# FFN operands turned in pairs: two f16 values as one fp32 word per TensorE transpose

## The chip, the cores and the metric

The kernel runs on the eight cores of one Trainium2 chip. Each core has five engines with queues of their own: TensorE (PE, its weight loads listed as PEld), VectorE (DVE), ScalarE (ACT), GpSimd (POOL) and SyncE (SP). The program is the same on all cores and each works on a batch element of its own; nothing passes between cores. The metric is the device time of the slowest core in microseconds.

## The reference

The input x has 8 batches of 8192 tokens with 1024 features. Two sublayers follow each other, each with a residual and a layer norm:

```python
x = x + _layernorm(_L0_attn_ref(_layernorm(x), Wqkv, bqkv, Wo, bo))
x = x + _layernorm(_L0_ffn_ref(_layernorm(x), w1, b1, w2, b2))
```

The attention is per token, over its 16 heads (16 by 16 scores). The FFN is a pair of quantized linear layers with a GELU between them:

```python
def act_quant(x):
    scale = 127.0 / jnp.clip(jnp.max(jnp.abs(x), axis=-1, keepdims=True), 1e-05)
    q = jnp.clip(jnp.round(x * scale), -128.0, 127.0) / scale
    return x + jax.lax.stop_gradient(q - x)

def weight_quant(w):
    scale = 1.0 / jnp.clip(jnp.mean(jnp.abs(w)), 1e-05)
    q = jnp.clip(jnp.round(w * scale), -1.0, 1.0) / scale
    return w + jax.lax.stop_gradient(q - w)

def bitlinear(x, w, b):
    xq = act_quant(rmsnorm(x))
    wq = weight_quant(w)
    return jnp.einsum('bsd,fd->bsf', xq, wq) + b
h = bitlinear(x, w1, b1)          # 1024 -> 4096
h = jax.nn.gelu(h, approximate=False)
return bitlinear(h, w2, b2)       # 4096 -> 1024
```

So activations are whole numbers from -127 to 127 times a scale per token, and weights are -1, 0 or 1 times one scale.

## The kernel before

A core takes its 8192 tokens in 64 tiles of 128. The kernel has two stages, and each engine has a program with its order written out by hand; engines wait for each other by counted semaphores only.

The **attention stage** (0 to about 1070 us) runs over the tiles with QKV projection, scores, softmax and the product with V, and writes its result to a scratch in DRAM. Beside it ScalarE prepares the FFN weights: it loads w1 and w2 in pieces of 128 rows by 1024 columns (`load_w` with `w_src`, on ScalarE's DMA queue, once to sum the magnitudes and once to quantize), turns them into -1, 0, 1 as fp8 and writes them to a scratch. Rows of w1T and w2T are input features, that is the contraction index. At the stage's end the two fp8 weight matrices are loaded to stay: `w1` [128, 8, 4096] and `w2` [128, 32, 1024], where the second index is the tile of 128 contraction rows.

The **FFN stage** is a software pipeline with one iteration per tile. In iteration `it` TensorE does, in this order: the output projection pY of tile y = it+1 (16 matmuls of 512 columns); then eight chunks, each with 8 matmuls of the first layer into pH (tile b = it) and 8 of the second into pF (tile c = it-2); behind chunks 3 to 6 (counted from 0) a block of eight transposes of `gq` (tile q = it-1); and at the end one block for `uq` (tile y). These five blocks turn the quantized activations so that features lie on the partitions:

- `uq` [128, 1024] and `gq` [128, 4096] are f16. VectorE makes them by scaling and adding 1536 (`MAGIC`), which leaves the rounded whole number in the low bits of an f16 value (`u_quant`, `g_quant`).
- `turn_u` and `turn_g` transpose eight pieces of 128 by 128 into the one PSUM bank `pG`. The piece is the stationary operand, so each transpose has a weight load of its own, and the identity `idh` is the moving one.
- ScalarE subtracts 1536 and writes bf16 to `uT` or `gT` (`evac_u` L603, `evac_g` L610), 1024 values per partition and block.

`pG` is a single buffer. A block waits until the one before it has been evicted (semaphore gXE), and an eviction waits for its block (gX) and for the matmuls that read the buffer it overwrites. ScalarE's order in an iteration is: GELU of chunks 0 to 2, `abs_z` of tile y, GELU 3, eviction 1, GELU 4, eviction 2, and so on, then `evac_u` and one long Square over `hb`. VectorE's order is: `f_evac`, `y_add` (yb L764, which waits for pY), `g_quant`, then the evictions of pH (`hb` L821) with `out_row`, `z_row`, `z_stats`, `u_quant` between them. GpSimd computes the powers for the norms. SP issues the loads of x and of the attention result, and the stores of the output.

## Time and profile before

| what | value |
|---|---|
| median of two timed runs | 3279.04 us (3277.31 to 3280.78) |
| the profiled execution, its own time | 3280.34 us |
| its span, slowest core | 3278.8 us (cores 3265.0 to 3278.8) |
| TensorE busy | 2955.5 us (90%), 20295 matmuls |
| TensorE weight loads | 1439.9 us (44%) |
| VectorE busy | 2374.3 us (72%) |
| ScalarE busy | 1632.1 us (50%) |
| GpSimd busy | 416.9 us (13%) |
| DMA | 268.16 MB, mean 82 GB/s |

The busy time is the union of an engine's instructions. The matmuls of TensorE overlap in the record, so a matmul of 512 columns has a recorded length of 0.38 us, while the next one starts 0.2157 us after it; how long a run of matmuls takes is read from the starts. A share of the whole span mixes two stages with different limits; the tables of stretches keep them apart.

### The profile page before, as it was taken

To read this page: it belongs to the slowest core of one execution; us is meant where nothing else is said; L and a number is where in the kernel's file an instruction comes from. 1 tells how busy PE (TensorE), PEld (TensorE's weight loads), DVE (VectorE), ACT (ScalarE), POOL (GpSimd) and SP (SyncE) were. 2 spreads that over 40 slices of the span, in tenths; PEclk is the share of its full clock that TensorE was granted. 3 is DMA by queue.
4 is the path that set the end of the run, shared out by engine and by line. 5 is a ranking of instruction groups with operands and counts; after the bars stand their busy time and mean duration, and the time that the engine had idled before them with its cause. 6 is when DMAs were issued, how large, how long until landed. Compare 5 with 4: busy or idle time off the path is not lost.

```text
span 3278.8 us, 58427 instructions; the slowest of 8 cores (3265.0 to 3278.8 us)
## 1 busy us (share of the span) xinstructions
PE 2955.5 (90%) x20295; PEld 1439.9 (44%) x20482; DVE 2374.3 (72%) x4042; ACT 1632.1 (50%) x1922; POOL 416.9 (13%) x1096
## 2 busy tenths in 40 slices
PE   4888888888871799999999999999999999999997
PEld 2444444444430344444444444444444444444443
DVE  2577777667663677778787777877778787777874
ACT  2677777877850344443444444344444444444342
POOL 3111111111000111111111111111111111111110
PEclk9999999999995899999999999999999999999999
DMA  9776766666546111111111111111111111111100
GB/s 145 184 197 186 197 159 180 171 170 180 158 128 186 30 42 33 45 37 36 46 33 48 33 42 40 35 47 33 47 35 40 42 34 48 33 45 37 36 23 26
DMA packets 283810, 268.16 MB, mean 82 GB/s; under 512 B 216064, under 2 KB 230400, under 8 KB 281088
## 3 DMA queue, kind: packets, MB, share of 16 engines
q1 hardware_dynamic: 230992, 148.47, 15.9%
q10 hardware_dynamic: 27648, 75.51, 7.9%
q0 software_dynamic: 24880, 40.42, 6.2%
q8 instruction: 169, 2.77, 0.4%
q14 instruction: 121, 0.99, 0.1%
HBM read 197.21 MB, written 75.50 MB: 83 GB/s over the span
## 4 chain that ended last, share of the span: by engine, by line
PE 43%; DVE 34%; issue 12%; ACT 6%; DMA 3%; DVEq 1%; POOL 0%; SPq 0%; ACTq 0%; POOLq 0%
PE pF L498 11%; PE pH L485 10%; PE pj L370 8%; PE pY L470 7%; DVE gq L843 4%; DVE pT L698 3%; DVE hb L821 3%; PE pG L458 3%; DVE yb L764 2%; DVE zb L785 2%; DVE fb L775 2%; DMA xs<-x 2%; ACT gT L610 2%; DVE bnz L790 1%; DVE bny L766 1%
## 5 line engine op out<-in xcount | busy, mean ns | idle before, releaser
L485 PE MATMUL pH<-w,uT 128*128 128x512 fp8e4 x4096 | 968.7, 380 | 5.7 <-DVE hb L821 4.2
L498 PE MATMUL pF<-w,gT 128*128 128x512 fp8e4 x4096 | 966.0, 379 | 3.6 <-DVE fb L752 3.6
L627 ACT ACTIVATE hb<-hb 128x512 f32<-128x512 f32 x512 | 320.6, 626 | 1089.0 <-DVE hb L821 1088.9
L498 PEld LDWEIGHTS pF<-w,gT 128*128 128x128 bf16 x4096 | 400.5, 98 | 486.4 <-issue 4.5
L370 PE MATMUL pj<-tT,wq 128*128 128x512 bf16 x1924 | 475.9, 391 | 129.7 <-DVE vn L671 103.4
L821 DVE SCALAR_TENSOR_TENSOR hb<-pH,two,b1b 128x512 f32<-128x512 f32 x512 | 380.4, 743 | 283.2 <-PE pH L485 276.3
L485 PEld LDWEIGHTS pH<-w,uT 128*128 128x128 bf16 x4096 | 390.7, 98 | 431.3 <-issue 9.4
L826 DVE TENSOR_REDUCE gm<-hb 128x1 f32<-128x512 f32 x512 | 346.5, 677 | 17.8 <-ACT hb L627 17.8
L370 PEld LDWEIGHTS pj<-tT,wq 128*128 128x128 bf16 x2048 | 188.8, 100 | 341.7 <-issue 153.9
L610 ACT ACTIVATE gT<-pG,mmag 128x1024 bf16<-128x1024 f16 x256 | 282.9, 1105 | 82.0 <-PE pG L458 82.0
L470 PE MATMUL pY<-wo,ol 128*128 128x512 bf16 x961 | 224.2, 387 | 23.5 <-DMA ol<-oscr 20.2
L381 PE MATMUL pj<-wq,tT 128*128 128x512 bf16 x1024 | 233.3, 379 | 2.8 <-ACT kT L525 1.9
L635 ACT ACTIVATE gsq<-hb 128x4096 bf16<-128x4096 f32 x64 | 230.9, 3608 | 0.1
L698 DVE STREAM_TRANSPOSE pT<-pn 32x512 bf16<-32x512 bf16 x256 | 179.9, 703 | 14.4 <-DVE pn L692 11.6
L458 PE MATMUL pG<-idh,gq 128*128 128x128 f16 x2048 | 156.8, 220 | 26.9 <-ACT gT L610 26.9
L458 PEld LDWEIGHTS pG<-idh,gq 128*128 128x128 f16 x2048 | 132.3, 98 | 101.8 <-issue 56.4
L708 DVE CAST oT<-pO 128x512 bf16<-128x512 f32 x128 | 82.5, 686 | 123.0 <-PE pO L409 123.0
L339 POOL TENSOR_SCALAR pts<-two 128x1 f32<-128x1 f32 x64 | 12.3, 192 | 1169.4 <-ACT gsq L635 1169.4
L843 DVE TENSOR_SCALAR gq<-hb,sv 128x4096 f16<-128x4096 f32 x64 | 150.6, 2353 | 11.6 <-DVE sv L839 11.5
L470 PEld LDWEIGHTS pY<-wo,ol 128*128 128x128 bf16 x1024 | 99.1, 99 | 130.8 <-issue 28.9
L381 PEld LDWEIGHTS pj<-wq,tT 128*128 128x128 bf16 x1024 | 99.2, 98 | 126.5 <-issue 8.6
L524 ACT ACTIVATE kT<-pj,bqk_sb 64x512 bf16<-64x512 f32 x128 | 87.9, 687 | 100.8 <-PE pj L370 99.3
(97 smaller groups left out, 2865.9 us busy)
## 6 DMA issues: line engine op xcount, KB each, us to landing
wst<-w1T ACTq DMA_DIRECT2D x64, 512.0 KB, 4.9
wst<-w2T ACTq DMA_DIRECT2D x64, 512.0 KB, 4.8
xb<-x SPq DMA_DIRECT2D x64, 512.0 KB
out<-fb SPq DMA_DIRECT2D x64, 512.0 KB
xs<-x POOLq DMA_DIRECT2D x120, 256.0 KB, 5.1
vscr<-vn SPq DMA_DIRECT2D x128, 128.0 KB, 2.5
vh<-vscr SPq DMA_DIRECT2D x128, 128.0 KB, 5.5
oscr<-oT SPq DMA_DIRECT2D x16, 1024.0 KB, 9.2
```

The source lines that it names most:

```text
L370: ins = t.matmul(pj[:, n % 3, :], wq[:, et, 128 * k:128 * k + 128], tT[st % 2][:, et, :], start=(et == 0), stop=(et == 7))
L381: ins = t.matmul(pj[:, n % 3, :], tT[st % 2][:, et, 128 * i:128 * i + 128], wq[:, et, 2 * E + 512 * half:2 * E + 512 * half + 512], start= ...
L458: ins = t.transpose(pG[:, k, :], gq[:, k0:k0 + 128], idh[:])
L470: ins = t.matmul(pY[:, 512 * half:512 * half + 512], ol[y % 3][:, et, :], wo[:, et, 512 * half:512 * half + 512], start=(et == 0), stop=(e ...
L485: ins = t.matmul(pH[:, n % 3, :], uT[b % 2][:, et, :], w1[:, et, 512 * ch:512 * ch + 512], start=(et == 0), stop=(et == 7))
L498: ins = t.matmul(pF[:, 512 * half:512 * half + 512], gT[c % 2][:, kt, :], w2[:, kt, 512 * half:512 * half + 512], start=(kt == 0), stop=(k ...
L610: s.activation(gT[q % 2][:, 8 * part:8 * part + 8, :], pG[:], ACT.Identity, bias=mmag[:, 0:1]).then_inc(SM["gXE"], 1)
L627: s.activation(hb[:, 512 * c:512 * c + 512], hb[:, 512 * c:512 * c + 512], ACT.Gelu).then_inc(SM["gE"], 1)
L698: ins = v.transpose(pT[32 * j:32 * j + 32, :, 32 * j:32 * j + 32], pn[32 * j:32 * j + 32])
L821: v.scalar_tensor_tensor(hb[:, 512 * c:512 * c + 512], pH[:, n % 3, :], k1[b % 2][:, 0:1], b1b[:, 512 * c:512 * c + 512], ALU.mult, ALU.ad ...
L826: own.done(v.tensor_reduce(gm[:, c:c + 1], hb[:, 512 * c:512 * c + 512], AX, ALU.max, apply_absolute_value=True))
L843: v.tensor_scalar(gq[:], hb[:], gca[:, 0:1], MAGIC, ALU.mult, ALU.add).then_inc(SM["gR"], 1)
```

## The change

A 128 by 256 piece of f16 values is read as a 128 by 128 piece of fp32 words, each word holding the values of an even feature and of the odd one behind it. One fp32 transpose turns 128 words, so a block has four transposes in place of eight, and `pG` holds [128, 4, 128] fp32, in the same bank. After it, partition p of piece k has for each token q the pair of the features 256k + 2p and 256k + 2p + 1. The eviction reads the bank as f16 again, in its order in memory, and writes the even feature of the pair to one tile of 128 contraction rows and the odd one to the next, 128 elements (256 bytes) further on. So the contraction tiles hold features in another order than before, and `w_src` loads the rows of w1 and w2 in that order: rows r0, r0+2, ... r0+254 instead of 128 neighbours. The sums are over the same products. The identity is fp32 instead of f16.

```diff
@@ -59,7 +59,7 @@
     dqm = ext("qmask", [8, 128], BF16)
     dkm = ext("kmask", [8, 128], BF16)
     did = ext("ident", [128, 128], BF16)
-    dih = ext("ident16", [128, 128], F16)
+    dih = ext("identf", [128, 128])
     dout = nc.dram_tensor("out", [s_len, E], F32, kind="ExternalOutput").ap()
     vscr = nc.dram_tensor("vscr", [nt, 2, 64, E], BF16, kind="Internal").ap()
     oscr = nc.dram_tensor("oscr", [nst, 128, 8, 16, 32], BF16, kind="Internal").ap()
@@ -73,7 +73,7 @@
         ones = tile(ctx, "ones", [128, 128])
         nhalf = tile(ctx, "nhalf", [128, 4])
         idb = tile(ctx, "idb", [128, 128], BF16)
-        idh = tile(ctx, "idh", [128, 128], F16)
+        idf = tile(ctx, "idf", [128, 128])
         mmag = tile(ctx, "mmag", [128, 1])
         m192 = tile(ctx, "m192", [128, 1])
         p192 = tile(ctx, "p192", [128, 1])
@@ -150,7 +150,7 @@
         with ExitStack() as pb:
             pY = pb.enter_context(nc.psum_tensor("pY", [128, E], F32))
             pH = pb.enter_context(nc.psum_tensor("pH", [128, 3, 512], F32))
-            pG = pb.enter_context(nc.psum_tensor("pG", [128, 8, 128], F16))
+            pG = pb.enter_context(nc.psum_tensor("pG", [128, 4, 128], F32))
             pF = pb.enter_context(nc.psum_tensor("pF", [128, E], F32))
 
         names = ["wqL%d" % i for i in range(6)]
@@ -171,9 +171,11 @@
             return 4 * min(max(it - 1, 0), nt) + min(max(it + 1, 0), nt)
 
         def w_src(q):
+            a = q // 4 if q < 32 else q - 32
+            r0 = 256 * (a // 2) + a % 2
             if q < 32:
-                return dw1[128 * (q // 4):128 * (q // 4) + 128, 1024 * (q % 4):1024 * (q % 4) + 1024]
-            return dw2[128 * (q - 32):128 * (q - 32) + 128, :]
+                return dw1[r0:r0 + 255:2, 1024 * (q % 4):1024 * (q % 4) + 1024]
+            return dw2[r0:r0 + 255:2, :]
 
         def w_dst(q):
             if q < 32:
@@ -206,7 +208,7 @@
                 for p in range(2):
                     sp.dma_start(out=xs[T][64 * p:64 * p + 64, :], in_=x_pair(T)[p]).then_inc(SM["xF%d" % T], 16)
             sp.dma_start(out=idb[:], in_=did).then_inc(SM["idL"], 16)
-            sp.dma_start(out=idh[:], in_=dih).then_inc(SM["idL"], 16)
+            sp.dma_start(out=idf[:], in_=dih).then_inc(SM["idL"], 16)
             sp.dma_start(out=bqk[:], in_=dbqk).then_inc(SM["cL"], 16)
             sp.dma_start(out=bvb[:], in_=dbv.partition_broadcast(128)).then_inc(SM["cL"], 16)
             for s in range(nt + LAG_O):
@@ -445,17 +447,17 @@
                 t.wait_ge(SM["uR"], y + 1)
                 if fill[0]:
                     t.wait_ge(SM["gXE"], fill[0])
-                for k in range(8):
-                    ins = t.transpose(pG[:, k, :], uq[:, 128 * k:128 * k + 128], idh[:])
+                for k in range(4):
+                    ins = t.transpose(pG[:, k, :], uq[:, 256 * k:256 * k + 256].bitcast(F32), idf[:])
                 ins.then_inc(SM["gX"], 1)
                 fill[0] += 1
 
             def turn_g(q, part):
                 t.wait_ge(SM["gR"], q + 1)
                 t.wait_ge(SM["gXE"], fill[0])
-                for k in range(8):
-                    k0 = 1024 * part + 128 * k
-                    ins = t.transpose(pG[:, k, :], gq[:, k0:k0 + 128], idh[:])
+                for k in range(4):
+                    k0 = 1024 * part + 256 * k
+                    ins = t.transpose(pG[:, k, :], gq[:, k0:k0 + 256].bitcast(F32), idf[:])
                 ins.then_inc(SM["gX"], 1)
                 fill[0] += 1
 
@@ -595,19 +597,20 @@
             s.wait_ge(SM["avR"], nt)
             s.wait_ge(SM["oF"], 16 * nst)
             fill = [0]
+            pairs = pG[:].bitcast(F16).rearrange("p k (q e) -> p k q e", e=2)
 
             def evac_u(y):
                 s.wait_ge(SM["gX"], fill[0] + 1)
                 if y >= 2:
                     s.wait_ge(SM["hR"], 8 * (y - 1))
-                s.activation(uT[y % 2][:], pG[:], ACT.Identity, bias=mmag[:, 0:1]).then_inc(SM["gXE"], 1)
+                s.activation(uT[y % 2][:].rearrange("p (k e) q -> p k q e", e=2), pairs, ACT.Identity, bias=mmag[:, 0:1]).then_inc(SM["gXE"], 1)
                 fill[0] += 1
 
             def evac_g(q, part):
                 s.wait_ge(SM["gX"], fill[0] + 1)
                 if q >= 2:
                     s.wait_ge(SM["fR"], q - 1)
-                s.activation(gT[q % 2][:, 8 * part:8 * part + 8, :], pG[:], ACT.Identity,
+                s.activation(gT[q % 2][:, 8 * part:8 * part + 8, :].rearrange("p (k e) q -> p k q e", e=2), pairs, ACT.Identity,
                              bias=mmag[:, 0:1]).then_inc(SM["gXE"], 1)
                 fill[0] += 1
 
@@ -896,7 +899,7 @@
     bqkv = f(bqkv)
     return dict(
         wqT=f(np.asarray(Wqkv).T), bqk=f(bqkv[:2 * E].reshape(16, 128).T), bv=f(bqkv[2 * E:].reshape(1, -1)),
-        ident=np.eye(128, dtype=ml_dtypes.bfloat16), ident16=np.eye(128, dtype=np.float16),
+        ident=np.eye(128, dtype=ml_dtypes.bfloat16), identf=np.eye(128, dtype=np.float32),
         woT=f(np.asarray(Wo).T), bo=f(bo).reshape(1, -1), w1T=f(np.asarray(w1).T), b1=f(b1).reshape(1, -1),
         w2T=f(np.asarray(w2).T), b2=f(b2).reshape(1, -1), qmask=qm, kmask=km)
```

## Rows read from the trace of the kernel before

**Rows 1.** The page's slices: TensorE's busy tenths in 40 equal parts of the span.
```profile
PE   4888888888871799999999999999999999999997
```

**Rows 2.** Stretches: us from:to, length, busy us by engine (count), clock, DMA share, GB/s.
```profile
1200.00:3200.00 2000.00, 1972.48 (x10802) 959.22 (x10859) 1569.53 (x2717) 875.51 (x946) 261.79 (x767) 1.00 0.13 39
2011.87:2045.68 33.81, 33.42 (x183) 16.27 (x184) 26.56 (x47) 14.80 (x16) 4.43 (x13) 1.00 0.13 40
```

**Rows 3.** TensorE's timeline: start, length, operation, count, idle before it.
```profile
2003.41 0.61 PE L458 MATMUL pG<-idh,gq 128*128 128x128 f16 x8
2003.86 1.89 PE L485 MATMUL pH<-w,uT 128*128 128x512 fp8e4 x8
...
2007.31 0.61 PE L458 MATMUL pG<-idh,gq 128*128 128x128 f16 x8
...
2015.11 1.89 PE L485 MATMUL pH<-w,uT 128*128 128x512 fp8e4 x8
...
2033.33 0.61 PE L458 MATMUL pG<-idh,gq 128*128 128x128 f16 x8 [0.34 <-ACT gT L610]
```

**Rows 4.** Groups by line: busy us, mean ns, idle before and its releaser.
```profile
L458 PE MATMUL pG<-idh,gq 128*128 128x128 f16 x2048 | 156.8, 220 | 26.9 <-ACT gT L610 26.9
```

**Rows 5.** Waits: TensorE's from 1100 us on, VectorE's from 1200 to 3200 us.
```profile
PE pG L458 <- ACT gT L610: 26.9, 62, 2.7
...
DVE yb L764 <- PE pY L470: 31.0, 59, 0.9
```

**Rows 6.** The chain that ended last, in one iteration: start, length, what.
```profile
2015.45 1.24 DVE yb L764
...
2032.18 1.01 ACT gT L610
```

**Rows 7.** Weight loads of three lines: ns minimum/median/maximum, first and last start, shape.
```profile
L458 PEld LDWEIGHTS pG<-idh,gq x2048: 95/98/152, 1113.2 to 3244.2; 128*128 128x128 f16 x187
...
L409 PEld LDWEIGHTS pO<-pT,vh x1024: 106/110/178, 122.4 to 1032.9; 128*64 128x64 bf16 x171
...
L426 PEld LDWEIGHTS pO<-wtot,ones x2: 190/190/190, 468.5 to 468.7; 128*128 128x128 f32 x2
```

**Rows 8.** Timeline around the one fp32 matmul.
```profile
468.72 0.17 PE L426 MATMUL pO<-wtot,ones 128*128 128x2 f32 x1
468.72 0.19 PEld L426 LDWEIGHTS pO<-wtot,ones 128*128 128x128 f32 x1
...
468.75 0.25 PE L426 MATMUL pO<-wtot,ones 128*128 128x2 f32 x1
```

**Rows 9.** Timeline of the weight loads of the block that waited.
```profile
2033.30 0.46 PEld L458 LDWEIGHTS pG<-idh,gq 128*128 128x128 f16 x8 [0.80 <-issue]
```

**Rows 10.** ScalarE's groups, shapes apart.
```profile
L627 ACT ACTIVATE hb<-hb 128x512 f32<-128x512 f32 x512 | 320.6, 626 | 1089.0 <-DVE hb L821 1088.9
...
L635 ACT ACTIVATE gsq<-hb 128x4096 bf16<-128x4096 f32 x64 | 230.9, 3608 | 0.1
...
L524 ACT ACTIVATE kT<-pj,bqk_sb 64x512 bf16<-64x512 f32 x128 | 87.9, 687 | 100.8 <-PE pj L370 99.3
```

**Rows 11.** ScalarE's timeline: two evictions of one iteration.
```profile
2004.17 1.11 ACT L610 ACTIVATE gT<-pG,mmag 128x1024 bf16<-128x1024 f16 x1 [0.75 <-PE pG L458]
...
2011.97 1.11 ACT L603 ACTIVATE uT<-pG,mmag 128x1024 bf16<-128x1024 f16 x1 [0.73 <-PE pG L449]
```

**Rows 12.** DMA issues: queue, count, KB each, median us to landing.
```profile
wst<-w1T ACTq DMA_DIRECT2D x64, 512.0 KB, 4.9
wst<-w2T ACTq DMA_DIRECT2D x64, 512.0 KB, 4.8
...
idh<-ident SPq DMA_DIRECT2D x1, 32.0 KB, 17.7
```

**Rows 13.** Timeline of the first 27 us: the identity's issue, TensorE's first instruction.
```profile
6.90 0.50 SPq L209 DMA_DIRECT2D idh<-ident  x1
...
26.34 1.01 PE L349 MATMUL pX<-idb,tn 128*128 128x128 bf16 x8 [26.34 <-DVE tn L661]
```

## The prediction

> **What bounds the kernel now.** One execution spans 3278.8 us on the slowest core. I read the page's slices first [rows 1]: from slice 15 on, which is the FFN stage, TensorE shows 9 in every slice but the last. The next view is the table of stretches [rows 2]. In the 2000 us from 1200 to 3200 us TensorE is busy 1972 us (98.6%), VectorE 1570 and ScalarE 876, at clock 1.00, so this stage runs at 2.4 GHz and TensorE's own work is its bound to within 1.4%. One iteration (from one pY to the next, 2011.87 to 2045.68) takes 33.81 us; TensorE is busy 33.42 us of it.
>
> Then the timeline of TensorE over the iteration [rows 3]. Two chunks of eight 512-column matmuls take 3.45 us (2003.86 to 2007.31), 0.2157 each, and a block of eight f16 transposes takes 0.45 us (2003.41 to 2003.86), 0.0556 each. An iteration has 144 matmuls, 31.06 us, and five blocks, 2.23 us: 33.29 together. The transposes of gq are 2048 [rows 4], those of uq by the code a quarter as many: 2560 instructions, 320 blocks, 142 us of the run. That is all this change can touch on TensorE, and halving it is the ceiling: 71 us, 2.2%.
>
> The remaining half microsecond is a wait: the second block of an iteration (2033.33) starts 0.34 us late, released by the eviction of the first [rows 3]. The table of waits has it 62 times, 26.9 us, 0.43 each [rows 5]. The chain that ended last [rows 6] says what feeds it: the end of pY releases VectorE's yb (2015.45), then VectorE runs its statistics, g_quant, out_row, z_row and z_stats, ScalarE takes abs_z and a GELU and only then evicts block one (2032.18 to 2033.19). TensorE covers the same stretch with its own work and arrives 0.3 to 0.4 us earlier. So there are two loops of nearly one length, joined at pY's end and at block two.
>
> **The transposes, from eight per block to four.** The data is the stationary operand (the names read pG<-idh,gq: moving, then stationary). Each fp32 word carries two f16 values, so 128 words per transpose and four transposes per block. Columns streamed fall from 1024 to 512 per block. What I don't know is what one fp32 transpose costs, as the trace has none. Three groups of rows bound it.
> Loads first [rows 7]: the weight load of 128 f16 columns is recorded with 98 ns, of 64 bf16 columns 110, of 128 fp32 columns 190 (medians). Twice as many f16 columns load faster than half as many in L409, and the same number in fp32 takes 92 ns more: fp32 weights load plainly slower.
> Then when the matmul behind such a load gets going [rows 8]. The one fp32 matmul of the kernel (L426, 2 columns, at full clock) leaves two loads and two matmuls. The first load hides behind a matmul in flight. The second starts at 468.72, as the first matmul does, and the second matmul ends at 469.00, lasting 0.25 where the first lasts 0.17; if its own work is 0.17 too, it began in effect at 468.83. So an fp32 load holds its matmul up for about 0.11 us. For f16 [rows 3, 9] the load starts at 2033.30 and the matmul at 2033.33: 0.03.
> The moving side is the fp32 identity, 128 columns: at the f16 price 0.0556 us, at twice that 0.11, which still hides under the next load.
> Overlapped as the f16 ones are (the load of k+1 starts with matmul k), four fp32 transposes take 3 x 0.11 + 0.0556 = 0.386 us, against 0.445: 0.059 us less per block. With the identity streaming at half speed they take 0.44, no gain. The ends: if the load costs nothing, 4 x 0.0556 = 0.222 (0.222 less); if every transpose leaves two load-and-matmul pairs as L426 does, 8 x 0.11 = 0.88 (0.435 more). I take 0.386, because its load comes from the only fp32 row, and nothing forces a transpose, which adds no products, into two passes.
> The Trainium skill ("TensorE: Matmul & The Clock Gate", section Weight-path perf modes) says that the fast weight load is on for 128 weights when the input is not FP32. That speaks against this change, and the rows agree with it: 190 ns against 98. The same page (section Terms) calls the transpose mode 4x faster for FP32, which no row here shows; by it one pass and not several would be right.
>
> **What of that reaches the end.** Per iteration: block one saves 0.059, but block two waits for its eviction in any case, so the wait grows by 0.059 and nothing is gained. Block two begins on an idle array, so its first load is bare: 0.11 where f16 shows 0.03, +0.08, less 0.059: +0.02. Blocks three, four and the uq block save 3 x 0.059 = 0.177; their first loads hide behind a 0.2157 us matmul. Sum -0.157 us, over 62 iterations -9.7 us. VectorE's yb waits 31 us for pY in 59 iterations of the stretch [rows 5], so an earlier pY finds VectorE ready.
>
> **The evictions.** ScalarE still moves 1024 values per block out of one bank, read in their old order. Now it writes them alternately to two places 256 bytes apart. Its price is about 0.83 ns per element plus a fixed part [rows 10]: 626 ns for 512 elements, 3608 for 4096. The eviction of K (L524) writes runs of only two bf16 values to scattered places, and takes 687 ns for 512 from PSUM with a bias; adding 512 x 0.83 = 426 gives 1113 ns, which is what the contiguous eviction of 1024 takes (1.11 us) [rows 11]. So scattering costs nothing there. A run of one is not shown; I take zero extra. If there is an extra, cover differs by place: the evictions of blocks two, three and four end at the latest 2.0 us ahead of the next block (2004.17 + 1.11 = 5.28, next block 7.31), uT's ends 2.0 us before pH begins (2013.08 to 2015.11) [rows 3, 11]. Only block one's lies on the chain, and there each microsecond counts 62 times.
>
> **The rest, all at nothing.** The weight tiles take every second row. The row is 4 KB of contiguous memory as before; w1's rows are 16 KB apart already and land in 4.9 us, w2's are adjacent and land in 4.8 [rows 12], so spacing doesn't show, and the 128 loads on ScalarE's queue stay 128. If they did slow down, ScalarE would stand at wst in the attention stage by as much as each landed late, and its evictions of Q and K behind that. The identity grows from 32 to 64 KB; it is issued on SP's queue at 6.90 us and lands after 17.7, at 24.6, while TensorE starts at 26.34, released by VectorE's tn [rows 12, 13]: 1.7 us of cover. pG keeps its bank and its single buffer; no semaphore or wait is added, and nothing is moved past a queue.
>
> The profiled execution took 3280.34 us, 1.5 over its span and 1.3 over the median of the two timed runs. 3280.3 - 9.7 = 3270.6, and on the median 3269.3; I say 3270. Half-speed streaming would give about +5 us (0.08 x 62 on block two), 3285; a load of 0.09 instead of 0.11 gives 0.06 more per block, about 3259. So 3255 to 3290 is this case's own range.
>
> **Rivals.**
> *Two passes per transpose (slower).* For it: the only fp32 matmul in the trace is split. Against: it multiplies, and a transpose need not. Price: 0.88 per block, +0.435; five blocks +2.18 us, of which block one's vanishes in the wait of 0.43, plus 0.08 for the bare load: +1.83, x 62 = +113, and some 4 us in the first and last iterations: 3397. TensorE stays the bound, longer. It decides the sign by 2% once a transpose takes over about 0.19 us (65 us / 62 + 0.43 = 1.48 per iteration, 0.30 per block on 0.445, divided by four).
> *The split at eviction is dear.* The alternating write costs up to one more element time each: 1024 x 0.83 = 0.85 us. For it: no row shows runs of one. Against: L524. It hits block one's eviction and block two's start, 62 x 0.85 = +53, with my saving +43: 3323. Below 2% unless an eviction passes about 2.3 us. The Trainium skill ("SBUF — State Buffer", section Door 1) has a line of 16 bytes that wants two hits in a row or pays a penalty; L524's runs of two would just satisfy it and the new runs of one would not, so it is this rival.
> *The load is free.* Then 0.222 per block: four of five blocks count, 0.89 - 0.04 for VectorE's own path to yb, x 62 = 53, and up to 10 where iterations don't wait: 3217 to 3227. Against: the 190 ns.
>
> **How the numbers follow.** My case 0.57; two passes 0.20; dear eviction 0.12; free load 0.07; the rest (load and stream one after the other, 0.165 per transpose, about +44) 0.04. Without the two-pass case the others end between 3217 and 3325, which with the noise of the runs gives 3215 to 3335 and leaves out 2 in 10. Two per cent is 66 us, about what a measurement here can tell from no change. Faster by more needs nearly the whole ceiling: 0.02. Slower by more is the two-pass case and a bit of the dear eviction: 0.22. Within: 0.76.
>
> **What would show it.** pG groups with 1280 matmuls and 1280 loads; 2560 of each would mean two passes. Loads of about 190 ns. A block of 0.38 to 0.44 us from its first matmul to the next pH. The eviction at 1105 to 1115 ns. TensorE's wait for gT near 0.5 us, 62 times. The second block's matmul 0.11 behind its load. The attention stage unchanged. I'm wrong if the moving fp32 identity streams at a quarter of the speed, which no row excludes, or if the eviction grows. At a quarter, 4 x 4 x 0.0533 = 0.85 per block would look in time like two passes.

## The result, and the profile after

| | before | after |
|---|---|---|
| median | 3280.63 us | 4117.4 us (4083.9 to 4126.4) |
| ratio | | 1.2535, interval 1.2491 to 1.2580 |
| profiled execution, span | 3278.8 us | 4121.1 us |

The change makes the kernel 25% slower; 3270 us was forecast, within 3215 to 3335. The loss is in the FFN stage. In some executions, of whatever kernel, some cores are granted a lower clock for a while (ratios leave out those that it made clearly longer, and e2 is read in core 0, which it spared): in the profiled one after, core 0, which is read below, had 0.81 in the attention stage and lost some 40 us there, while cores 2 to 5 did not and span 4069 to 4077 us. So the change itself costs about 800 us: 12.4 in each of 62 iterations, and some 30 outside them.

The page after, its groups of instructions (line, engine, operation, count | busy us, mean ns | idle before and its releaser):

```profile
L613 ACT ACTIVATE gT<-pG,mmag 128x1024 bf16<-128x1024 f16 x256 | 1223.7, 4780 | 143.5 <-PE pG L460 143.5
...
L630 ACT ACTIVATE hb<-hb 128x512 f32<-128x512 f32 x512 | 395.0, 772 | 718.1 <-DVE hb L824 718.0
...
L460 PE MATMUL pG<-idf,gq 128*128 128x128 f32 x1024 | 186.6, 313 | 439.2 <-ACT gT L613 439.2
...
L606 ACT ACTIVATE uT<-pG,mmag 128x1024 bf16<-128x1024 f16 x64 | 307.2, 4801 | 37.5 <-PE pG L451 37.5
L460 PEld LDWEIGHTS pG<-idf,gq 128*128 128x128 f32 x1024 | 132.1, 159 | 534.3 <-issue 518.3
```

The first row is the answer. An eviction of 1024 values took 1.11 us before [rows 11] and takes 4.78 us now, 320 times. The GELU (L630) has the same work as before [rows 10], and its mean rose from 626 to 772 ns: those right behind an eviction take 0.92 (what that is worth is read under e4). TensorE has half as many transposes, one load and one matmul each, but its idle time before them rose from 26.9 us [rows 4] to 439.2.

Its waits between 1300 and 4000 us (total us, times, longest):

```profile
PE pG L460 <- ACT gT L613: 400.4, 141, 5.3
PE pH L487 <- ACT uT L606: 101.9, 58, 1.8
PE pG L451 <- ACT gT L613: 94.5, 58, 1.6
```

Before there was one wait per iteration in this place, 0.43 us [rows 5]. Now there are four. The timeline of TensorE over one iteration shows them in order (start, length, count, idle before):

```profile
2386.38 3.62 PE L472 MATMUL pY<-wo,ol 128*128 128x512 bf16 x16
2391.76 1.89 PE L487 MATMUL pH<-w,uT 128*128 128x512 fp8e4 x8 [1.76 <-ACT uT L606]
...
2405.57 0.60 PE L460 MATMUL pG<-idf,gq 128*128 128x128 f32 x4
...
2407.73 1.89 PE L500 MATMUL pF<-w,gT 128*128 128x512 fp8e4 x8
2414.53 1.09 PE L460 MATMUL pG<-idf,gq 128*128 128x128 f32 x4 [4.91 <-ACT gT L613]
2415.40 3.62 PE L487 MATMUL pH<-w,uT 128*128 128x512 fp8e4 x8
2418.82 2.03 PE L500 MATMUL pF<-w,gT 128*128 128x512 fp8e4 x8
2420.69 0.63 PE L460 MATMUL pG<-idf,gq 128*128 128x128 f32 x4
...
2426.41 0.63 PE L460 MATMUL pG<-idf,gq 128*128 128x128 f32 x4 [1.64 <-ACT gT L613]
...
2432.11 0.63 PE L451 MATMUL pG<-idf,uq 128*128 128x128 f32 x4 [1.63 <-ACT gT L613]
2432.58 3.62 PE L472 MATMUL pY<-wo,ol 128*128 128x512 bf16 x16
```

From pY to pY it is 46.20 us; it was 33.81 [rows 2]. The idle numbers are counted from a matmul's modelled end, so from the starts each wait is about 0.16 longer. The four waits are 1.93 + 5.07 + 1.80 + 1.78 = 10.58 us, against 0.50 for the one before: +10.1. Behind the long wait the eight matmuls at 2415.40 need 3.42 us to the next group where 1.73 is usual: 0.43 each is 512 columns at 1.2 GHz. From 2414.53 to 2420.69 it is 6.16 us for work that takes 3.93 at 2.4 GHz: +2.2. Together that is 12.3 of the 12.4.

And ScalarE in the same stretch:

```profile
2409.63 4.75 ACT L613 ACTIVATE gT<-pG,mmag 128x1024 bf16<-128x1024 f16 x1
...
2413.89 0.92 ACT L630 ACTIVATE hb<-hb 128x512 f32<-128x512 f32 x1
...
2415.76 4.78 ACT L613 ACTIVATE gT<-pG,mmag 128x1024 bf16<-128x1024 f16 x1 [0.96 <-PE pG L460]
...
2421.47 4.80 ACT L613 ACTIVATE gT<-pG,mmag 128x1024 bf16<-128x1024 f16 x1 [0.50 <-PE pG L460]
```

Block one is turned at 2405.57 and its eviction starts at 2409.63, behind abs_z and a GELU, as in [rows 6]. The same instructions lead up to it, 0.8 us later behind block one than before (4.06 us for 3.26; e9 shows why), and the 4.75 us come on top.

The third block (2420.69) shows no wait in this iteration, but that does not make the 2.2 us the clock's price. Block two's eviction ends at 2420.54, so at full clock TensorE would have arrived earlier and waited. Blocks held by a dear eviction alone stand 5.70 to 5.72 us apart (2420.69, 2426.41, 2432.11), these two 6.16. So of the 2.2 us, 1.8 are block two's eviction in any case, and the clock adds about 0.4: the slow transposes let that eviction start 1.23 us behind its block instead of 0.78.

What did not change: with cores 2 to 5, at the old clock, the attention stage takes as long as before; the weight rows in steps of two land in 4.6 and 5.0 us against 4.9 and 4.8 [rows 12].

### The profile page after: what moved, and what is told of

It reads as the page before. It is cut to its first block, busy times and chain, and to the rows that moved or that the text cites. A ratio compares the mean times of both kernels' runs of the same rounds, so it can differ in the third digit from the quotient of the medians.

```text
span 4121.1 us, 56054 instructions; the slowest of 8 cores (4069.4 to 4121.1 us)
## 1 busy us (share of the span) xinstructions
PE 3267.7 (79%) x19202; PEld 1508.5 (37%) x19202; DVE 2376.0 (58%) x4042; ACT 2761.5 (67%) x1922; POOL 541.0 (13%) x1096
## 4 chain that ended last, share of the span: by engine, by line
ACT 36%; PE 26%; DVE 18%; issue 15%; DMA 2%; POOL 1%; DVEq 1%; ACTq 1%; SPq 0%; POOLq 0%
ACT gT L613 25%; PE pj L372 10%; ACT gsq L638 6%; PE pj L383 4%; DVE gq L846 4%; PE pG L460 4%; PE pH L487 3%; PE pF L500 3%; DVE hb L824 2%; DVE zb L788 2%; DVE fb L778 2%; DVE pT L701 1%; DVE bnz L793 1%; ACT hb L630 1%; PE pG L451 1%
## 5 line engine op out<-in xcount | busy, mean ns | idle before, releaser
L613 ACT ACTIVATE gT<-pG,mmag 128x1024 bf16<-128x1024 f16 x256 | 1223.7, 4780 | 143.5 <-PE pG L460 143.5
L487 PE MATMUL pH<-w,uT 128*128 128x512 fp8e4 x4096 | 1059.6, 406 | 117.2 <-ACT uT L606 112.2
L630 ACT ACTIVATE hb<-hb 128x512 f32<-128x512 f32 x512 | 395.0, 772 | 718.1 <-DVE hb L824 718.0
L372 PE MATMUL pj<-tT,wq 128*128 128x512 bf16 x2048 | 575.8, 434 | 37.1 <-DVE vn L674 35.8
L460 PE MATMUL pG<-idf,gq 128*128 128x128 f32 x1024 | 186.6, 313 | 439.2 <-ACT gT L613 439.2
L606 ACT ACTIVATE uT<-pG,mmag 128x1024 bf16<-128x1024 f16 x64 | 307.2, 4801 | 37.5 <-PE pG L451 37.5
L460 PEld LDWEIGHTS pG<-idf,gq 128*128 128x128 f32 x1024 | 132.1, 159 | 534.3 <-issue 518.3
L383 PE MATMUL pj<-wq,tT 128*128 128x512 bf16 x1024 | 278.5, 434 | 4.0 <-ACT kT L527 3.9
L341 POOL TENSOR_SCALAR pts<-two 128x1 f32<-128x1 f32 x64 | 12.3, 192 | 2007.4 <-ACT gsq L638 2007.4
L526 ACT ACTIVATE qT<-pj,bqk_sb 64x512 bf16<-64x512 f32 x128 | 87.9, 687 | 127.9 <-PE pj L372 125.9
L324 POOL TENSOR_TENSOR two<-pts,nhalf 128x1 f32<-128x1 f32 x64 | 161.1, 2517 | 9.8 <-POOL pts L322 0.4
```

Of the source, the lines that this page charges most:

```text
L372: ins = t.matmul(pj[:, n % 3, :], wq[:, et, 128 * k:128 * k + 128], tT[st % 2][:, et, :], start=(et == 0), stop=(et == 7))
L383: ins = t.matmul(pj[:, n % 3, :], tT[st % 2][:, et, 128 * i:128 * i + 128], wq[:, et, 2 * E + 512 * half:2 * E + 512 * half + 512], start= ...
L460: ins = t.transpose(pG[:, k, :], gq[:, k0:k0 + 256].bitcast(F32), idf[:])
L487: ins = t.matmul(pH[:, n % 3, :], uT[b % 2][:, et, :], w1[:, et, 512 * ch:512 * ch + 512], start=(et == 0), stop=(et == 7))
L606: s.activation(uT[y % 2][:].rearrange("p (k e) q -> p k q e", e=2), pairs, ACT.Identity, bias=mmag[:, 0:1]).then_inc(SM["gXE"], 1)
L613: s.activation(gT[q % 2][:, 8 * part:8 * part + 8, :].rearrange("p (k e) q -> p k q e", e=2), pairs, ACT.Identity, bias=mmag[:, 0:1]).then ...
```

## The experiments

All edits are to the FFN stage. "The read-split kernel" is e2.

**e1: the change's eviction alone, on the old transposes.**

```diff
+pairs = pG[:].rearrange("p (k a) r -> p k (a r)", a=2).rearrange("p k (q e) -> p k q e", e=2)
-s.activation(gT[q % 2][:, 8 * part:8 * part + 8, :], pG[:], ...)
+s.activation(gT[q % 2][:, 8 * part:8 * part + 8, :].rearrange("p (k e) q -> p k q e", e=2), pairs, ...)
```

> The kernel before with its eight f16 transposes; only the eviction writes alternately to two places 256 bytes apart, reading in order as before. The features then stand in another order than the weight rows, so the output is another one; the work is the same. Theory W (the alternating write of single bf16 values costs ScalarE 4.7 us in place of 1.1 per block, and that alone is the loss): evictions 4.7 to 4.8 us, and the whole 4080 to 4140 us. Rival P (the fp32 transposes or what they leave in PSUM make the eviction or TensorE slow): evictions stay at 1.11 us, the whole 3270 to 3290 us.

Measured: 4079.3 us median, ratio 1.247 (1.241 to 1.254), and in its profile:

```profile
L611 ACT ACTIVATE gT<-pG,mmag 128x1024 bf16<-128x1024 f16 x256 | 1223.2, 4778 | 134.7 <-PE pG L458 134.7
```

The whole loss appears with eight f16 transposes per block. So the pair transposes and the fp32 bank have no part in it, and neither have the weight rows.

**e2: pairs kept, even and odd split by the read.**

```diff
-pairs = pG[:].bitcast(F16).rearrange("p k (q e) -> p k q e", e=2)
+pairs = pG[:].bitcast(F16).rearrange("p k (q e) -> p k e q", e=2)
-uT[y % 2][:].rearrange("p (k e) q -> p k q e", e=2)
+uT[y % 2][:].rearrange("p (k e) q -> p k e q", e=2)      # gT likewise
```

> The changed kernel, but the even and odd features are split on the reading side: the eviction reads every second f16 value of the bank and writes 128 in a row. Same tiles, same result. Theory W: evictions 1.1 us if a step of 4 bytes in PSUM is free, the whole 3260 to 3285 us, TensorE's blocks at 0.43 us against 0.445. Rival A (any eviction through a four-dimensional pattern, or any split, is slow): evictions stay over 4 us, the whole over 4000 us. Rival P: likewise over 4000 us.

Measured: ratio 0.9998 (0.9988 to 1.0009). Evictions take 1105 ns; no loss is left, nor any gain. Its TensorE in core 0 (timeline, then a group of weight loads):

```profile
2002.97 0.60 PE L460 MATMUL pG<-idf,gq 128*128 128x128 f32 x4
2003.41 1.89 PE L487 MATMUL pH<-w,uT 128*128 128x512 fp8e4 x8
...
2028.97 0.63 PE L460 MATMUL pG<-idf,gq 128*128 128x128 f32 x4 [0.35 <-ACT gT L613]
2029.44 1.89 PE L487 MATMUL pH<-w,uT 128*128 128x512 fp8e4 x8
```

```profile
L460 PEld LDWEIGHTS pG<-idf,gq 128*128 128x128 f32 x1024 | 123.6, 141 | 94.1 <-issue 57.1
```

Four fp32 transposes take 0.44 us (2002.97 to 2003.41), eight f16 ones 0.445: half the instructions, the same time. The block behind the wait takes 0.47, so its bare first load adds 0.03, not 0.11.

**e3: pairs left side by side, stationary operands loaded with a step of two.**

```diff
+tl[:].rearrange("p (k r) q -> p k (r q)", r=2)[:, k, e:256:2]     # as lhsT, for uT[:, et, :] and gT[:, kt, :]
```

> The changed kernel, but nothing is split at eviction: the bank is written as it stands, pairs side by side, and the matmuls of both layers load their stationary operand with a step of two elements. Theory W: evictions 1.1 us; the whole 3260 to 3285 us if the stepped weight load stays under the 0.2157 us of its matmul, which a load of 98 ns leaves room for; if the step makes loads longer than 0.21 us, 128 matmuls per iteration stretch and it is over 3400 us. Rival P: evictions stay over 4 us.

Measured: ratio 0.9995 (0.9983 to 1.0006). Loads of the step of two are recorded with 98 ns, as the contiguous ones. So there are two ways around the dear write, and neither gains.

**e4 and e5: single copies of 1024 values, each form by itself.** They run one after another behind the kernel's last work. A view of each line gives instruction, count, and minimum/median/maximum in ns.

> The kernel before, with single copies timed behind its last work, three times each: ScalarE copies 1024 f16 values of the bank to bf16 in SBUF in 15 forms (contiguous; single values alternating over 256, 64, 16 and 4 bytes; every second, fourth and eighth element in rising order; runs of two and of one over 1024 bytes; fp32 output; stepped and alternating reads; source in SBUF), and VectorE in three. The output rows are those of the kernel before. Theory W: 1.1 us contiguous, 4.7 to 4.8 us for alternation over 256 and 1024 bytes in single bf16 values, whatever the source; runs of two 1.1 to 1.3 us. Line theory (a new line of SBUF per element is what costs): alternation over 4 bytes and every second element stay cheap, alternation over 16 bytes and every eighth element in rising order are dear. Narrow-write theory (every 2-byte element that isn't followed by its neighbour in the same 4-byte word costs a read and a write back): every second element is as dear as alternation, alternation over 4 bytes too, and fp32 output at any distance costs 1.1 us. The GELU right behind an alternating write takes about 0.3 us more than behind a contiguous one, as in the trace after the change (0.92 against 0.63 us).

In this order: contiguous; alternating over 256, 16 and 4 bytes; every second element; every fourth; every eighth (512 values); pairs alternating over 1024 bytes; fp32 alternating over 512 bytes; read with a step of two:

```profile
L651 ACT ACTIVATE gT<-pG,mmag x6: 1114/1114/1115, 3268.9 to 3396.2; 128x1024 bf16<-128x1024 f16 x6
...
L654 ACT ACTIVATE gT<-pG,mmag x6: 4767/4770/4773, 3272.5 to 3410.7; 128x1024 bf16<-128x1024 f16 x6
...
L660 ACT ACTIVATE gT<-pG,mmag x3: 4794/4794/4794, 3301.7 to 3311.5; 128x1024 bf16<-128x1024 f16 x3
...
L663 ACT ACTIVATE gT<-pG,mmag x3: 1114/1114/1114, 3316.4 to 3318.8; 128x1024 bf16<-128x1024 f16 x3
...
L666 ACT ACTIVATE gT<-pG,mmag x3: 1394/1394/1394, 3320.0 to 3323.0; 128x1024 bf16<-128x1024 f16 x3
...
L669 ACT ACTIVATE gT<-pG,mmag x3: 2522/2523/2523, 3324.5 to 3329.7; 128x1024 bf16<-128x1024 f16 x3
...
L672 ACT ACTIVATE gT<-pG,mmag x3: 2522/2522/2522, 3332.3 to 3337.5; 128x512 bf16<-128x512 f16 x3
...
L675 ACT ACTIVATE gT<-pG,mmag x3: 1141/1141/1141, 3340.1 to 3342.6; 128x1024 bf16<-128x1024 f16 x3
...
L683 ACT ACTIVATE hb<-pG,mmag x3: 2021/2021/2021, 3358.4 to 3362.7; 128x1024 f32<-128x1024 f16 x3
...
L689 ACT ACTIVATE gT<-pG,mmag x3: 1114/1114/1114, 3368.4 to 3370.8; 128x1024 bf16<-128x1024 f16 x3
```

The alternation costs 4.77 to 4.80 us at each distance tried from 16 to 1024 bytes, and from SBUF as from PSUM (4.80). Over 4 bytes it is free. Reading the PSUM bank with a step or in alternation is free for ScalarE (1.114 us). Every fourth element for 1024 values and every eighth for 512 both touch 512 pieces of 16 bytes and both take 2522 ns: so the price goes by the piece of 16 bytes, (2522 - 250) / 512 = 4.44 ns (4.43 in the rule below), and 256 of them plus 250 give 1384, where every second element measured 1394. Pairs and fp32 values, which fill whole 4-byte words, cost 1.73 per change ((2021 - 250) / 1024). The eviction of K [rows 10] fits: 256 pairs, 256 x 1.73 + 250 = 693 ns, measured 687. Neither of the two rival theories alone does this: the narrow-write one fails at alternation over 4 bytes, and the line theory at pairs. That made a rule with numbers, which the second set was to break:

> A second set of single copies behind the kernel before, ten forms on ScalarE and four on VectorE. The first set fits a rule: each time the output moves to another 16-byte line ScalarE spends the longer of 0.83 ns per element and a fixed price, 4.43 ns if a 4-byte word of the line was written only in part and 1.73 ns if all its words were whole, plus 250 ns per instruction. By it: alternation over 8 bytes inside a line 1.11 us; pairs every 16 bytes 1.14; pairs starting at an odd element (each touches two words in part) 2.52; runs of four over 1024 bytes 1.11; four places in turn 4.79; fp32 every second element 1.14, every fourth 2.02; 256 elements alternating 1.38, in fp32 0.70. Rival (the price is per 2-byte element that stands alone, whatever line it is in): alternation over 8 bytes 4.8. Rival (the price is per change of line, whole words or not): pairs every 16 bytes 2.5. VectorE showed 4.67 for the alternation against 0.69; by the same rule runs of two take 1.1 or less, every second element 1.2 to 1.4, every fourth 2.3 to 2.5, fp32 alternating 1.8 to 2.1.

| form on ScalarE | by the rule, us | measured |
|---|---|---|
| alternating over 8 bytes | 1.11 | 1.114 |
| pairs every 16 bytes | 1.14 | 1.158 |
| pairs from an odd element | 2.52 | 2.523 |
| runs of four over 1024 bytes | 1.11 | 1.114 |
| four places in turn | 4.79 | 4.807 |
| fp32, every second / every fourth | 1.14 / 2.02 | 1.158 / 2.052 |
| 256 values alternating, bf16 / fp32 | 1.38 / 0.70 | 1.387 / 0.701 |

Its sharpest line is the pair that starts at an odd element: as many values and changes as the pairs above it, but both words written in part, and over twice the time. With it fall two further rivals, a price per 2-byte value that stands alone (alternation over 8 bytes would take 4.8 us) and one per change of piece, whole words or not (pairs every 16 bytes would take 2.5).

```profile
L657 ACT ACTIVATE gT<-pG,mmag x3: 1158/1158/1159, 3277.8 to 3280.3; 128x1024 bf16<-128x1024 f16 x3
...
L661 ACT ACTIVATE gT<-pG,mmag x3: 2522/2523/2523, 3281.5 to 3286.7; 128x1024 bf16<-128x1024 f16 x3
```

VectorE behaves alike: 690 ns contiguous, 4667 alternating, 1225 with the read-side split, 1037 for pairs over 1024 bytes, 1293 for every second, 2421 for every fourth element, 1918 for fp32 alternating. The GELU behind an alternating write took 0.92 us against 0.63, as in the kernel. That is no further cost. Its record begins 0.50 us before the write's ends (in the trace above 2413.89, against 2409.63 + 4.75 = 2414.38), where behind a contiguous write it is 0.10. From one copy to the next with two GELUs between them it is 6.01 us with alternating copies and 2.44 with contiguous ones: 3.57 more, and the copies alone differ by 3.66. The expectations of e8, e10 and e11 counted the 0.3 us as a cost.

**e6 and e7: what sets 0.109 us per fp32 transpose.** Each turns only half of the values, e6 half of the tokens and e7 half of the features.

```diff
-t.transpose(pG[:, k, :], gq[:, k0:k0 + 256].bitcast(F32), idf[:])
+t.transpose(pG[:, k, 0:64], gq[0:64, k0:k0 + 256].bitcast(F32), idf[0:64, 0:64])     # e6
+t.transpose(pG[0:64, k, :], gq[:, k0:k0 + 128].bitcast(F32), idf[:])                 # e7
```

> The kernel with the split on the reading side, but each fp32 transpose takes only the first 64 tokens: 64 columns of the identity move, the stationary operand keeps its 128 columns. The other 64 tokens of the bank stay stale, so half of the turned values are old ones; evictions and matmuls are as many and as large. It asks what sets 0.109 us per fp32 transpose. Stream theory (fp32 columns stream at half the rate, 128 x 2 / 2.4 GHz = 0.107): the block falls from 0.44 to about 0.22 us. Load theory (the fp32 weight load takes 0.107 and the stream hides under it): the block stays at 0.42 to 0.44. The whole changes by under 1% either way, 3230 to 3285 us.

> The same kernel, but each fp32 transpose takes only the first 64 words of its piece: 64 stationary columns, all 128 columns of the identity move. Half of the turned values are stale. Stream theory: the block stays at 0.43 to 0.44 us. Load theory: it falls to about 0.22 to 0.25. If both limits stand at the same 0.107, the block stays in both runs. The whole 3230 to 3285 us.

The timelines, e6 first and then e7:

```profile
2004.40 0.32 PEld L463 LDWEIGHTS pG<-idf,gq 64*128 64x128 f32 x4 [0.42 <-issue]
2004.40 0.46 PE L463 MATMUL pG<-idf,gq 64*128 64x64 f32 x4
```

```profile
2004.37 0.60 PE L463 MATMUL pG<-idf,gq 128*64 128x128 f32 x4
2004.81 1.89 PE L490 MATMUL pH<-w,uT 128*128 128x512 fp8e4 x8
```

Halving the load (e7) changes nothing: 0.44 per block, 0.109 per transpose. Halving the stream (e6) does: a matmul is recorded with 0.224 us, so the four start (0.46 - 0.224) / 3 = 0.079 apart. That points to the stream: 128 fp32 columns in 0.109 us, where f16 has 0.0556, are half the rate. It is not a clean proof, as e6 also halves the partitions of the data. And the fall stops at 0.079 and not at 0.055, so the block takes 0.39 us and not the 0.22 that the stream theory gave; the load of 128 fp32 columns or the smaller form (which also delays the block's start by 0.09) may set that, which stays open. As a whole e6 spans 3285 us and e7 3276.

**e8 to e11: which eviction costs what.** The read-split kernel, with the alternating write put back in some evictions:

```diff
-s.activation(..., pairs, ...)
+s.activation(..., pairs_w, ...)   # e8: part 0; e9: evac_u; e10: parts 1, 2, 3; e11: first 512 values of part 0
```

> The kernel with the split on the reading side, except the first of the four gT evictions of a tile, which writes alternately. Of the prediction's claim that only this eviction lies on the chain: it takes 3.67 us more, and the GELU behind it 0.3 more; 62 x 3.67 = 228, so 3505 us, and up to 3540 if TensorE's clock falls in the longer wait. If something else hides it, under 3400.

> The kernel with the split on the reading side, except that the eviction of uT writes alternately. It ended 2.0 us ahead of pH before, so of 3.67 us more 1.7 should show as TensorE's wait for uT, 63 times: +105 us, 3385 us. If ScalarE's later Square, and with it g_quant, moves the chain of VectorE as well, up to 3450. If the cover is complete, 3280.

> The kernel with the split on the reading side, except that the evictions of blocks two, three and four write alternately. The prediction held these to be covered by 2.0 us. Each takes 3.67 us more and the GELU behind it 0.3: if the cover of 2.0 us per block holds, about 1.9 us show per block, and three of them give 62 x 5.7 = 353, so 3630 us. If the cover were whole, 3280; if there were none, 62 x 3 x 3.96 = 737, 4015 us.

> The kernel with the split on the reading side; the eviction of block one is two instructions, the first 512 elements alternating (2.5 us by the single copies), the other 512 read with a step (0.68 us). Block one's path grows by 2.1 us in place of 3.67. If its price is the time alone, 62 x 2.1 = 130 and 3410 us. The run with all of block one alternating cost 369 us, 62 x 5.95 where the eviction and the GELU explain 3.96; the theory is that the other 2 us are TensorE at 1.2 GHz behind the long wait. If the wait of about 2.5 us here doesn't lower the granted clock, the cost is 2.1 to 2.3 per iteration, 3410 to 3420 us; if the surplus has another source and scales, 62 x 3.2 = 196, 3475 us.

Against 3277 us, the span of e3's slowest core (cores 0 to 3 of the read-split kernel span 3265 to 3275): e8 spans 3646 (+369), e9 3456 (+179), e10 3643 (+366), e11 3483 (+206). e8's wait from 1200 to 3500 us, and its timeline at one block two:

```profile
PE pG L460 <- ACT gT L615: 230.8, 57, 4.4
...
2031.29 1.09 PE L460 MATMUL pG<-idf,gq 128*128 128x128 f32 x4 [4.28 <-ACT gT L615]
2032.17 3.62 PE L487 MATMUL pH<-w,uT 128*128 128x512 fp8e4 x8
...
2037.58 0.60 PE L460 MATMUL pG<-idf,gq 128*128 128x128 f32 x4
```

In the mean the wait grows from 0.40 (e2: 23.7 us in 59) to 4.05, by 3.65, which is the eviction's 3.67 (the iteration shown waits 0.2 longer than most). Then TensorE runs at 1.2 GHz: 6.29 us from 2031.29 to 2037.58 where 3.92 is usual, in the mean of 48 iterations 6.14. So the waits are 62 x 3.65 = 226 us of the 369, and the clock is 62 x 2.22 = 138, over a third. I had expected 3505 us, 3540 with the clock, and had that price too low. e11 was to show a wait too short to bring the clock down, and that expectation failed:

```profile
2045.88 1.01 PE L460 MATMUL pG<-idf,gq 128*128 128x128 f32 x4 [2.18 <-ACT gT L617]
2046.68 3.24 PE L487 MATMUL pH<-w,uT 128*128 128x512 fp8e4 x8
```

A wait of 2.18 us is followed by slow matmuls here too, in 46 of the 52 iterations from 1260 to 3180 us (not at 2010.25, for one); its granted clock from 1200 to 3200 us is 0.96, e8's 0.93. The waits, 2.22 in the mean, explain 1.82 x 62 = 113 of its 206 us, and the stretch behind them, 5.41 in the mean against 3.92, another 92. In e9 and e10, whose waits are 1.6 to 1.9 us, the clock is 1.00 throughout that stretch.

e9, with uT's eviction dear, came out just above the upper end expected (3450) and has two waits:

```profile
PE pH L487 <- ACT uT L607: 102.8, 58, 1.9
PE pG L460 <- ACT gT L614: 73.0, 57, 1.6
```

The first is the one expected: 1.77 us each (1.93 from the starts). The second is 1.28 where the read-split kernel has 0.40, though block one's eviction is not dear here. Its cause stands in the timeline: uT's eviction delays the Square behind it (it starts 4.6 us after pY does, 1.1 before), GpSimd's power for g_quant follows the Square, and VectorE stands 3 us for it.

```profile
2020.06 0.19 POOL L341 TENSOR_SCALAR pts<-two 128x1 f32<-128x1 f32 x1 [21.79 <-ACT gsq L639]
...
2021.06 0.21 DVE L838 TENSOR_SCALAR sv<-sv,two 128x1 f32<-128x1 f32 x1 [3.01 <-POOL two L343]
```

That is the chain of [rows 6], joined at another place. Together 1.93 + 0.88 per iteration are 174 of the 179 us. e10's blocks stand 5.72 us apart where 3.90 was; 3 x 1.82 are 339 of the 366 us, and block two's wait stays at 0.40 in the mean. The cover of 2.0 us was right; the eviction outgrew it. Up to the next block's start it is 1.87, as that start comes 0.16 behind the eviction's end, and 3.67 - 1.87 is the 1.8.

e8, e9 and e10 add up to 914 us, 114 more than the 800 of the whole. Block two's wait does add up: from block one's start to block two's it is 4.40 us in most iterations of e2, and 8.96 in the whole, 3.65 (e8) and 0.88 (e9) more. What does not is the stretch from block two to block three. In the mean the slow clock lengthens it by 2.2 us in e8 and block two's eviction by 1.8 in e10; in e1 and in the change, where both act, it is 2.3 and 2.4 and not 4.0, as the matmuls crawl while the eviction runs. That is some 105 of the 114 us, and it says what the clock costs in the whole: not e8's 138 us, but some 0.5 to 0.6 per iteration, 30 to 40 us.

**e12 to e14: the one wait that the read-split kernel shows, removed.**

```diff
 for c in range(8):
+    if c == 3 and 0 <= q < nt:
+        evac_g(q, 0)
     if c == 3 and y < nt:
         abs_z()
     ...gelu(c)...
-    if 0 <= q < nt and 3 <= c < 7:
+    if 0 <= q < nt and 4 <= c < 7:
         evac_g(q, c - 3)
```

> The kernel with the split on the reading side, and ScalarE evicts block one ahead of abs_z and the GELU of chunk 3 rather than behind them. The wait at block two (0.35 us, 62 times, 27 us) should go. If nothing else is late next, 3255 us, 0.8% below the kernel before. If abs_z and the GELU, now 1.1 us later, hold up VectorE (u_quant or the maxima), the wait comes back at the uq block or at pY, and it stays within 3275 to 3300 us.

> The kernel before, with its f16 transposes, and only ScalarE's order changed: block one is evicted ahead of abs_z and the GELU. It asks whether the pairs have any part in the gain of the run with both. If pairs are worth nothing (block 0.44 against 0.445, five per iteration, 62 iterations: 1.5 us), 3244 to 3248 us. If the wait had hidden a saving of the pairs, this run stays 5 us or more above the run with pairs.

> The kernel with pairs, the split on the reading side and block one evicted first, once more beside the f16 form on the same chip. 3243 to 3246 us.

Measured: e12 3244.4 us, ratio 0.9889 (0.9873 to 0.9906); e13, the same on the kernel before with f16 transposes, 3245.6, ratio 0.9892 (0.9878 to 0.9905); e14, e12 again, 3243.9, ratio 0.9886 (0.9870 to 0.9903). In e12 TensorE's waits at the gq blocks from 1100 us on, and its stretch from 1200 to 3200 us in the columns of [rows 2]:

```profile
PE pG L460 <- ACT gT L613: 1.8, 2, 1.1
```

```profile
1200.00:3200.00 2000.00, 1996.51 (x9841) 985.60 (x9840) 1595.05 (x2753) 884.17 (x961) 263.50 (x775) 1.00 0.13 39
```

The 62 waits are gone, nothing else is late in their place, and TensorE is busy 99.8% of this stretch. An iteration takes 33.26 us in the mean where the read-split kernel has 33.86: 0.6, of which 0.56 are the wait from the starts and 0.03 the bare load, x 62 = 37 us. I had expected 3255, as I had counted only the 27 us of idle time. Both e12 and e13 are 1.1% faster than the kernel before, a small gain but clear of the noise. The pairs' part of it is 1.7 us between e13 and e14, the size of 320 x 0.005, and within the noise.

## Why the prediction was wrong

**The bound was named right, and so were its loops.** TensorE bound the stage, its one wait was fed by the chain through VectorE and ScalarE, and removing that wait gave 0.6 us per iteration (e12), the half microsecond that it showed and a little more.

**The failed step is the eviction.** The prediction took zero extra for a run of one, and gave its rival at most one more element time per value, 0.85 us for an eviction. Measured are 3.67 us (e1, e4), over four times that end. The nearest row was read right, K's eviction in runs of two is free, and it was carried to runs of one across the very step that matters: a pair fills a 4-byte word, a single value does not. No row of before showed a single 2-byte write, and "one element time" as the price of scattering came from no row either; it was a guess in the place of a bound. An unknown write pattern on all 320 evictions, beside a chain with 2.0 us of cover, should have kept the range open upwards.
The prediction cited the Trainium skill ("SBUF — State Buffer", section Door 1), whose 16-byte line wants two hits in a row or pays a penalty. The rows of e4 agree on the 16 bytes (512 pieces cost 2522 ns, whether 8 or 16 bytes separate the values), but two hits alone don't save it: every fourth element hits each line twice and takes 2.52 us, and so does the pair from an odd element. Where page and run differ, the run decides, and there it is the half-written word. The rival built on it got 0.12 and was too cheap; it was the case that came.

**What follows a dear eviction was only partly seen.** "Only block one's lies on the chain" held for small extras. At 3.67 us all five show: blocks three, four and uq are held by 1.8 each beyond their cover (e10), pH by 1.93 for uT (e9), and uT once more through the Square, GpSimd and g_quant. That last way was in the order of ScalarE's program, and the prediction did not follow what is queued behind the instruction it put a price on. The clock was not in it at all: 2.2 us per iteration where only block one's eviction is dear (e8), about 0.5 in the whole, where block two's eviction covers the rest.

**The transposes.** One pass, one load and one matmul each (1024 of either for gq, not 2048): the rival of two passes is out. The load was taken for the limit, 0.11 us, from L426; e7 shows that halving the load changes nothing, and e2's loads are recorded with 141 ns, not about 190, and the bare one adds 0.03 us, not 0.11. What fits is the identity's stream at half rate (e6, with its reservation), which the prediction had as the case with no gain. The forecast block of 0.386 us measured 0.44. By that end of the term the prediction's sum was 3285 us instead of 3270, which would not have moved the verdict.
Of transpose mode, which the Trainium skill ("TensorE: Matmul & The Clock Gate", section Terms) calls 4x faster for FP32, the runs show one pass, and 0.109 us for 128 columns against 0.0556 in f16; none shows a factor of four.

**The things taken at nothing** (weight rows in steps of two, the larger identity, no new waits) did cost nothing: e2 has them all and ratio 0.9998.

## What to carry to other kernels

Price the writes of ScalarE and VectorE by the 4-byte word and the 16-byte piece: if a transform must split neighbours, split them on the read side, where a step is free for ScalarE and cost VectorE 0.53 us, not 4. Halving the number of transposes by widening the element halves nothing when the wider columns stream at half rate; ask for the time per byte turned. And when an instruction grows, follow everything queued behind it on its engine, and look in the trace whether TensorE's granted clock falls behind the wait that it makes, and whether something else would have filled that time anyway.

## What the runs showed of the hardware

- ScalarE, output to SBUF: about 250 ns, then per visited 16-byte piece the longer of 0.83 ns per element and 4.43 ns if a 4-byte word in it is written in part, 1.73 ns if all are whole. All 22 write forms tried, contiguous ones too, fit within 2%. VectorE's forms differ from it by at most 10%, apart from its faster contiguous copy and a read step, which costs it 0.53 us.
- Behind a dear write the next instruction on ScalarE is recorded 0.29 us longer, a GELU (0.92 for 0.63) as the Square (3.90 for 3.61), but it begins 0.50 us before the write's record ends, not 0.10. Together the two lose nothing beyond the write (e4).
- fp32 transposes of 128 columns start 0.109 us apart, f16 ones 0.0556; their loads are recorded with 141 ns. A stationary operand with a step of two elements loads as fast as a contiguous one.
- TensorE's granted clock fell to 1.2 GHz behind waits of 4.0 to 4.9 us (e8, the change), in 46 of 52 iterations behind one of 2.2 (e11); with waits of 1.6 to 1.9 (e9, e10) it was 1.00 from 1200 to 3200 us.
- GpSimd's power on one column (L324) takes 2.66 us where it meets VectorE's 4096-element g_quant, 0.57 otherwise. The late Square makes them meet; why that slows it was not tested. In e9:

```profile
2022.10 2.35 DVE L847 TENSOR_SCALAR gq<-hb,sv 128x4096 f16<-128x4096 f32 x1 [0.18 <-DVE sv L843]
...
2022.21 2.66 POOL L324 TENSOR_TENSOR two<-pts,nhalf 128x1 f32<-128x1 f32 x1
```
